# A graph layer with edge groups: the carried row by one product, another order on TensorE, one function table, a shorter bias product

**Profile.** The page is one execution under the profiler, slowest core; times in us unless marked ns, Lnnn a source line. Parts: engine busy times, 40 slices in busy tenths (PEclk is TensorE's granted clock), DMA queues, the critical chain, the costliest instruction groups (busy, mean ns, idle before and its releaser), DMA issues. The chain is left out here.

```text
span 2395.1 us, 46504 instructions
## 1 busy us (share of the span) xinstructions
PE 2087.3 (87%) x12380; PEld 1735.0 (72%) x12380; DVE 1650.8 (69%) x4225; ACT 1240.6 (52%) x2531; POOL 1117.1 (47%) x1149
## 2 busy tenths in 40 slices
PE   3658999999999999999998899927999999999997
PEld 2546677776767676767776555617999999999997
DVE  5657777777778887877786455535666666666665
ACT  2543555555555555555542233315666666666664
POOL 1457666666666666666664014451232222222222
PEclk9877999999999999999998555558999999999998
DMA  7566666666666656666664345547777776776775
GB/s 234 184 201 196 175 174 174 170 176 174 176 174 176 176 169 175 175 173 175 174 178 124 92 136 170 175 130 206 191 190 184 188 194 182 196 191 182 198 185 141
DMA packets 261174, 421.05 MB, mean 176 GB/s; under 512 B 48919, under 2 KB 184542, under 8 KB 260982
## 3 DMA queue, kind: packets, MB, share of 16 engines
q1 hardware_dynamic: 192710, 264.00, 35.6%
q0 software_dynamic: 61984, 149.58, 26.6%
q10 hardware_dynamic: 6416, 6.76, 0.8%
HBM read 348.84 MB, written 73.02 MB: 176 GB/s over the span
## 5 line engine op out<-in xcount | busy, mean ns | idle before, releaser
L396 POOL DMA_INDIRECT edge_G<-node_table,edge_idx x784 | 754.0, 962 | 382.2 <-issue 248.1
L1679 POOL DMA_INDIRECT out_x<-ffn_y,ffn_tags x108 | 199.5, 1847 | 584.5 <-ACT ffn_y L1789 557.5
L918 PE MATMUL edge_O<-edge_G,edge_oh 128*128 128x264 f32 x1568 | 456.7, 452 | 0.0
L918 PEld LDWEIGHTS edge_O<-edge_G,edge_oh 128*128 128x128 f32 x1568 | 343.5, 226 | 69.2
L1692 DVE TENSOR_TENSOR ffn_w_low<-ffn_w_whole,ffn_w_high 128x1368 fp32r<-128x1368 f32 x165 | 265.7, 1638 | 25.7 <-ACT ffn_w_high L1775 25.7
L879 PE MATMUL edge_RB<-edge_erw,edge_oht 128*128 128x32 f32 x1582 | 199.0, 279 | 90.9 <-ACT edge_oht L734 90.9
L879 PEld LDWEIGHTS edge_RB<-edge_erw,edge_oht 128*128 128x128 f32 x1582 | 192.9, 198 | 108.1 <-ACT edge_oht L734 57.5
L1775 ACT ACTIVATE ffn_w_high<-ffn_w_whole 128x1368 fp32r<-128x1368 f32 x165 | 228.7, 1386 | 8.2 <-DMA ffn_w_whole<-in_w2T 6.7
L595 DVE TENSOR_TENSOR edge_G<-edge_G,edge_W 128x1792 f32<-128x1792 f32 x112 | 225.6, 2014 | 0.2 <-ACT edge_W L761 0.2
L1807 ACT ACTIVATE ffn_h_high<-ffn_h 114x512 fp32r<-114x512 f32 x162 | 102.5, 633 | 191.0 <-DVE ffn_h L1721 191.0
L1724 DVE TENSOR_TENSOR ffn_h_low<-ffn_h,ffn_h_high 114x512 fp32r<-114x512 f32 x162 | 112.3, 693 | 113.3 <-ACT ffn_h_high L1807 113.3
(11 more groups left out here) (318 smaller groups left out, 5842.0 us busy)
## 6 DMA issues: line engine op xcount, KB each, us to landing
edge_dstb<-in_dst_cols SPq DMA_DIRECT2D x114, 448.0 KB
ffn_w_whole<-in_w1T SPq DMA_DIRECT2D x56, 684.0 KB, 4.8
ffn_w_whole<-in_w3T SPq DMA_DIRECT2D x56, 684.0 KB, 6.4
ffn_w_whole<-in_w2T SPq DMA_DIRECT2D x56, 684.0 KB
aggregate<-edge_osum SPq DMA_DIRECT2D x112, 132.0 KB
ffn_xr<-rows_by_expert SPq DMA_DIRECT2D x56, 258.0 KB, 2.8
edge_G<-node_table,edge_idx POOLq DMA_INDIRECT x784
node_table<-edge_G POOLq DMA_DIRECT2D x50, 144.0 KB, 2.4
```

The costliest lines, as they stand in the source:

```text
L396: pool.indirect_dma_start(G[:, b, t, :], None, table, bass.IndirectOffsetOnAxis(idx[:, half, b, t:t + 1], 0)).then_inc(gathered[b], 16)
L918: pe.matmul(pO[c][:, 0:AGG], oh[:, c, t, :], G[:, b, t, 0:AGG], start=(t == 0), stop=False)
L1679: pool.indirect_dma_start(out, bass.IndirectOffsetOnAxis(tags[:, b, tt, 0:1].bitcast(I32), 0), y[:, b, tt, :], None, bounds_check=NODES - ...
```

**Timings so far.**

| | us |
|---|---|
| time before, median of 3 (lowest to highest) | 2396.16 (2390.42 to 2397.61) |
| the profiled execution's own time | 2396.99 |
| its span | 2395.1 |
| TensorE busy (matmul) | 2087.3, 87% |
| VectorE busy | 1650.8, 69% |
| ScalarE busy | 1240.6, 52% |
| GpSimd busy | 1117.1, 47% |
| granted TensorE clock, mean of the span | 0.876 |

**Computes.**

```python
def reference(x, src, dst, edge_attr_16, edge_attr_4, ...):     # x 6250 x 256, 100000 edges sorted by dst
    xn = _layernorm(x)
    x = x + gnn(xn, ...) + mix(xn)
    return x + ffn(_layernorm(x))                                # 8 experts, top 2

# gnn: 8 heads of 32
    feat_src = (feat @ W_n).reshape(N, H, D)
    e = leaky((left[src] + right[dst] + em_e) / 3.0)
    a = exp(e - segment_max(e, dst)[dst]); a = a / segment_sum(a, dst)[dst]
    rst = segment_sum(feat_src[src] * a[:, :, None], dst)
# mix: 8 heads of 64
    k, v = instance_norm(k), instance_norm(v)
    dots = einsum('bhnd,bhne->bhde', k, v)
    out = einsum('bhnd,bhde->bhne', q, dots) / N
    return out @ w_out.T + b_out
```

**Change tried.**

- Node stage: moments run three tiles ahead, the low half is taken from the SBUF copy of the turned tile; most of the index work on VectorE moves from ahead of the node tiles to behind them, while the centring of the key-value weights moves into the node tiles. The clearing of the aggregate is issued behind the node tiles.
- One ScalarE table that holds logarithm and exponential is loaded once ahead of the groups.
- The carried row: the factor of eight heads is spread to 128 partitions by one product with a row of ones, the whole sums are scaled by it on VectorE, and one product with the indicator column adds the last row of them to row 0 of the next sums. The earlier extraction products (two on TensorE) are gone.
- Order on TensorE: the values or the keys of a node tile, and half of the key-value products, now stand between the turning of the ends and the scores of the next group; the one-hot columns on ScalarE are made two groups ahead.
- The mixing matrix is made within the last groups of the loop and not between two of them.
- The bias is added as a product of 33 rows in float32r (its high part in row 0 and its low part in row 32) and not of one row in f32.

```diff
--- before.py
+++ after.py
...
-        fd, fac, cs = sb("fd", [1, 2, H]), sb("fac", [1, 2, H]), sb("cs", [1, 2, AGG])
+        fd, fac, cs = sb("fd", [1, 2, H]), sb("fac", [P, 2, H]), sb("cs", [P, 2, AGG])
+        ones_row, bias_in = sb("ones_row", [1, P]), sb("bias_in", [33, DIM])
-        pR, pB, pS = pRB[:, 0:ET * HT], pRB[:, ET * HT:ET * HT + 4 * H], pRB[0:1, ET * HT + 4 * H:ET * HT + 5 * H]
-        pA, pC = pAC[0:H, 0:2 * P], pAC[0:1, 2 * P:2 * P + DIM]
+        pR, pB, pA = pRB[:, 0:ET * HT], pRB[:, ET * HT:ET * HT + 4 * H], pAC[0:H, 0:2 * P]
+        p_shift = [pAC[:, 2 * P + c * H:2 * P + c * H + H] for c in range(2)]
...
+            sp.dma_start(wq[:, :, :], w_q.rearrange("(k p) n -> p k n", p=P)).then_inc(mix_weights, 16)
+            sp.dma_start(wo[:, :, :], w_oT.rearrange("(k p) n -> p k n", p=P)).then_inc(mix_weights, 16)
+            sp.wait_ge(blank, 2)
+            for k in range(2):
+                sp.dma_start(bias_in[32 * k:32 * k + 1, :], b_out).then_inc(mix_weights, 16)
...
...
+            load_targets(2, 0, 1)
             sp.wait_ge(cleared, 16)
 
             def four_groups(i):
                 for b in range(4):
                     g, c, u = 4 * i + b, b % 2, 2 * i + b // 2
-                    load(g + 2, c, u + 1)
+                    load_targets(g + 3, 1 - c, u + c + 1)
+                    load_features(g + 2, c, u + 1)
                     if not (is_first(i) and b < 2):
                         store(g - 2, c, u - 1)
                     load_penalties(g + 2, c, u + 1)
...
             def low_nodes(t):
                 b = t % 2
-
-                dve.wait_ge(xT_high_ok, t + 1)
+                dve.wait_ge(xT_ok, t + 1)
                 dve.wait_ge(projected, since(t - 1))
-                dve.tensor_tensor(xT_low[:, b, :, :].rearrange("p k n -> p (k n)"), pT[b][:, 0:KC * P],
-                                  xT_high[:, b, :, :].rearrange("p k n -> p (k n)").bitcast(F32), ALU.subtract).then_inc(xT_low_ok, 1)
-
-            for t in range(2):
-                moments(t)
-                normalise(t)
+                dve.tensor_tensor(xT_low[:, b, :, :], xT[:, b, :, :], xT_high[:, b, :, :].bitcast(F32), ALU.subtract).then_inc(xT_low_ok, 1)
+
+            moments(0)
+            moments(1)
+            normalise(0)
+            normalise(1)
+            moments(2)
...
+            dve.memset(one[:, :], 1.0).then_inc(columns_ready, 1)
+
+            dve.wait_ge(scores_folded, 1)
+            for k in range(KC):
+                dve.tensor_copy(wcat[:, k, DIM:WID], pP[0][:, k * 2 * HT:(k + 1) * 2 * HT]).then_inc(wcat_ready, 1)
+            dve.wait_ge(high_weights, 1)
+            dve.tensor_tensor(wcat_low[:, :, :], wcat, wcat_high[:, :, :].bitcast(F32), ALU.subtract).then_inc(low_weights, 1)
+            low_nodes(0)
+
+            w3 = wkv[:, :, :].rearrange("p k (g d) -> p (k g) d", d=MDIM)
+            for t in range(NT):
+                if t == 20:
+                    dve.wait_ge(kv_weights, 16)
+                    dve.tensor_reduce(wmean[:, :], w3, AX.X, ALU.add).then_inc(centre, 1)
+                    dve.wait_ge(centre, 1)
+                    dve.tensor_scalar(wmean[:, :], wmean[:, :], 1.0 / MDIM, None, ALU.mult).then_inc(centre, 1)
+                if t == 23:
+                    dve.wait_ge(centre, 2)
+                    dve.tensor_tensor(w3, w3, wmean[:, :].rearrange("p (g o) -> p g o", o=1).to_broadcast([P, KC * GROUPS, MDIM]),
+                                      ALU.subtract).then_inc(centred, 1)
+                if t == 27:
+                    dve.wait_ge(high_weights, 2)
+                    dve.tensor_tensor(wkv_low[:, :, :], wkv[:, :, :], wkv_high[:, :, :].bitcast(F32), ALU.subtract).then_inc(low_weights, 1)
+                if t == 30:
+                    dve.wait_ge(mix_weights, 64)
+                    then(dve.tensor_copy(bias_parts[:, :], bias_in[:, :]))
+                    then(dve.tensor_tensor(bias_parts[32:33, :], bias_in[32:33, :], bias_parts[32:33, :].bitcast(F32), ALU.subtract))
+                    then(dve.tensor_scalar(ones_33[:, :], zeros[0:33, 0:P], 1.0, None, ALU.add))
+                if t + 3 < NT:
+                    moments(t + 3)
+                if t + 2 < NT:
+                    normalise(t + 2)
+                if t + 1 < NT:
+                    low_nodes(t + 1)
...
+                if front and b % 2 == 0 and key_there:
+                    scale_keys(key_u, key_q)
...
                     dve.wait_ge(tails_up, g + 1)
+                    if not (is_first(i) and b == 0):
+                        dve.wait_ge(fac_ok, g)
                     dve.wait_ge(pens_in[c], 16 * u + 16)
...
                     dve.tensor_tensor(dd[:, c, :], lb[:, c, 1:P + 1], pens[:, c, 1, :], ALU.add).then_inc(d_ok, 1)
+                if back:
+
+                    if not (is_first(ip) and bp < 2):
+                        wait_sums_of_two_before(dve, ip, bp)
+                    dve.wait_ge(fac_ok, gp + 1)
+                    if not (is_first(ip) and bp == 0):
+                        dve.wait_ge(osum_ok[1 - cp], up + cp)
+                    dve.tensor_tensor(cs[:, cp, 0:DIM].rearrange("p (h d) -> p h d", h=H), osum[:, 1 - cp, 0:DIM].rearrange("p (h d) -> p h d", h=H),
+                                      fac[:, cp, :].rearrange("p (h o) -> p h o", o=1).to_broadcast([P, H, GDIM]), ALU.mult).then_inc(cs_ok[cp], 1)
+                    dve.tensor_tensor(cs[:, cp, DIM:AGG], osum[:, 1 - cp, DIM:AGG], fac[:, cp, :], ALU.mult).then_inc(cs_ok[cp], 1)
+                if front:
 
                     if not (is_first(i) and b < 2):
                         wait_sums_of_two_before(dve, i, b)
                     dve.tensor_tensor(oh[:, c, :, :], iota_p.rearrange("p (o n) -> p o n", o=1).to_broadcast([P, ET, P]),
                                       rel[:, ds(g, 1), :].rearrange("p o (t n) -> p (o t) n", n=1).to_broadcast([P, ET, P]),
                                       ALU.is_equal).then_inc(oh_ok[c], 1)
-                if front and kv_there:
+                if front and b % 2 == 0 and low_there:
+                    low_again(low_u, low_q)
+                if front and var_there:
+                    variances(var_u, var_q, 1 - b % 2)
                     if b % 2:
-                        low_again(kv_u, kv_q)
-                    else:
-                        scale_keys(kv_u, kv_q)
-                if back:
-
-                    if not (is_first(ip) and bp < 2):
-                        wait_sums_of_two_before(dve, ip, bp)
-                    dve.wait_ge(fac_ok, gp + 1)
-                    dve.wait_ge(carry_up[1 - cp], up + 1)
-                    if front:
-                        dve.wait_ge(cd_up, g + 1)
-                    dve.tensor_tensor(cs[:, cp, 0:DIM].rearrange("p (h d) -> p h d", h=H), pC.rearrange("p (h d) -> p h d", h=H),
-                                      fac[:, cp, :].rearrange("p (h o) -> p h o", o=1).to_broadcast([1, H, GDIM]), ALU.mult).then_inc(cs_ok[cp], 1)
-                    dve.tensor_tensor(cs[:, cp, DIM:AGG], pS, fac[:, cp, :], ALU.mult).then_inc(cs_ok[cp], 1)
-                if front and b % 2 and var_there:
-                    variances(var_u, var_q)
+                        key_scales(var_u, var_q)
+
 
...
-
...
-                act.activation(xT_high[:, b, :, :].rearrange("p k n -> p (k n)"), turned_b, ACT.Copy).then_inc(xT_high_ok, 1)
-                act.wait_ge(xT_low_ok, t + 1)
+                act.activation(xT_high[:, b, :, :].rearrange("p k n -> p (k n)"), turned_b, ACT.Copy)
+                act.wait_ge(xT_low_ok, since(t - 1))
...
+                if t == 25:
+                    act.wait_ge(centred, 1)
+                    act.activation(wkv_high[:, :, :], wkv[:, :, :], ACT.Copy).then_inc(high_weights, 1)
                 if t + 1 < NT:
                     keep_turned(t + 1)
+                if t + 3 < NT:
+                    deviation(t + 3)
                 keep_projection(t)
 
-            act.wait_ge(ready, 1)
+            act.dma_start(agg_d[0:NP, :].rearrange("(t p) n -> p t n", p=P), zeros[:, 0:AGG].rearrange("p (o n) -> p o n", o=1)
+                          .to_broadcast([P, NT, AGG])).then_inc(cleared, 16)
+            act.preload_act_table_set("natural_log_exp_and_others")
...
-            def squares_and_values(u, q):
-                act.wait_ge(kv_ok, 2 * u + q + 1)
-                act.wait_ge(var_ok, 2 * u + q)
-                for h, p in enumerate((pK, pV)):
-                    act.activation(sq[:, h * INNER:(h + 1) * INNER], p[:, :], ACT.Square).then_inc(sq_ok, 1)
-                act.wait_ge(dots_ok, since(2 * u + q - 1))
+            def values(u, q):
+                act.wait_ge(values_ok, 2 * u + q + 1)
+                act.wait_ge(var_ok, 2 * (2 * u + q))
+                act.activation(sq[:, INNER:KV], pV[:, :], ACT.Square).then_inc(sq_v_ok, 1)
+                act.wait_ge(dots_ok, since(2 * (2 * u + q) - 2))
```

(163 more changed lines are left out.)

161 lines of the change are left out of this document (66 added, 95 removed).

**Predicted.** The prediction took the edge loop as bound by TensorE in program order, VectorE close behind, above a gather floor of 9.0 us a group. Savings of 100 + 20 + 10 = 130 us gave 2266 us, range 2190 to 2345.

**Effect.** Change in run time: -7.6%.

The changed kernel takes 2212.66 us (2207.6 to 2215.66) beside 2393.91 us (2390.42 to 2397.61) of the kernel before in the same runs: ratio 0.9241, 95% interval 0.9216 to 0.9265. That is 181 us less; the prediction had 130 us less.

What follows compares the result with a forecast made beforehand.

Steps and rivals of the forecast that it cites:

- 100 us for the loop: Edge stage: 0.5 + 0.4 = 0.9 us a group saved, about 100 us over 112 groups, nearly reaching the gather floor.
- What bounds the loop: Edge stage: TensorE in program order bounds the 10.2 us group, VectorE close behind; GpSimd's gathers set a 9.0 us floor.
- The one-hot columns: Edge stage: made two groups ahead, they take away perhaps half of TensorE's 0.8 us a group wait before its scores.
- The extraction products: Edge stage: taking the extraction product off TensorE saves 0.7 us a group; a small added product costs 0.2 us.
- The order on TensorE: Edge stage: VectorE waits 1.7 us a group before its scans for the turned ends; no saving of its own was counted.
- The table loads: Edge stage: loads, 38.5 us at one line, leave ScalarE, mostly off the path, though helping the columns come early.
- Combine stage: Short bias product saves 0.8 us a tile, 40 us for 50 tiles; counted as 20 us because scatters have their own pace.
- Node stage: TensorE waits 18.2 us for weights and 45.8 us for normalised tiles; 10 us counted, since index work comes back behind tiles.
- The other side: Edge stage: VectorE's 1.7 us wait grows 0.8 us a group, more than TensorE saves; near 2440 us; slower given 0.09.

**Why the prediction was right on the direction and short on the size.**

The main cause of the measured 181 us is the edge loop, which went from 10.20 to 8.97 us a group, 136 us in all, because the engines wait far less for each other in program order; at 8.97 us seven gathers on GpSimd, 8.7 us, set its pace. The largest single part is the making of the one-hot columns two groups ahead on ScalarE: put alone into the kernel before, it brought the time from 2397.7 to 2315.4 us, 82 us, and taken alone out of the changed kernel it cost 92 us. The prediction added up 100 us for the loop, 20 us for the combine stage and 10 us for the node stage; in the profiled executions they gave 136.2, 30.6 and 18.5 us.

- **What bounds the loop.** The prediction read TensorE in program order as the bound, with VectorE close behind, and the gathers as a floor of 9.0 us. This was right: the loop fell to the pace of the gathers and no further. With one gather in seven left out the kernel took 2167.3 us, 45 us less.

- **The one-hot columns.** The prediction expected half of the 0.8 us wait of the scores to go, 0.4 us a group. This is the term that was mis-sized most: the columns alone, in the kernel before, gave 10.20 - 9.47 = 0.73 us a group, 81 us of the loop. The whole wait went. The columns keep their place on ScalarE, behind the weights of the messages, which in the kernel before waited 2.3 us a group for VectorE; but made two groups ahead they are needed only one turn later.

- **The extraction products.** The prediction counted 0.5 us a group, net, for taking the extraction off TensorE: 0.7 us for its larger product, less 0.2 us for the small new one. That net came out partly by luck: the smaller product that went too, 12.4/59 = 0.2 us, wasn't counted, and the new one takes 20.8/55 = 0.4 us. The size is right where TensorE's time counts (with the columns one group ahead and the table loads back, two products of that size cost 54 us, 0.48 us a group), but in the changed loop they cost nothing: put back, the kernel took 2207.5 us beside 2212.7. So the changed loop didn't need this saving.

- **The order on TensorE.** The prediction named a wait that is gone in the changed kernel, VectorE's 1.7 us a group for the turned ends, and gave it no term of its own. From the kernel with the columns alone, 9.47 us a group, to the changed one, 8.97 us, there are 56 us more. At most some 10 of them belong to the mixing matrix, which is now made within the last groups: the last five steps of the loop took 53.6 us with the columns alone and 43.3 us in the changed kernel. The rest, 46 us or more, wasn't parted. The order on the three engines and the new form of the carried row are enough for it, since with two products of the extraction's size put back the loop still went at 8.96 us a group. That they are needed for it isn't shown: with the columns alone TensorE was busy for 478 of 500 us, so taking the extraction products off it might have brought as much, and no run has only these two changes. Without the columns two groups ahead the same order gains nothing: with columns, table loads and products put back, a group took 10.35 us.

- **The table loads.** The prediction put them mostly off the path; they are. Put back, the kernel took 2214.8 us beside 2212.7.

- **Combine stage.** The prediction estimated 0.8 us a tile for the short bias product, 40 us in all, and counted 20 us, because the scatters have a pace of their own. The stage up to its last scatter gave 30.6 us. The bias takes 0.58 us of TensorE a tile where it took 1.22 us: 0.64 us a tile and 32 us for 50 tiles, so the estimate was somewhat large. The cut to a half was the greater error: nearly all of the 32 us came out, and VectorE's wait for TensorE's sum fell from 98.0 to 69.2 us.

- **Node stage.** The prediction counted 10 us, and 18.5 us were measured. TensorE's wait for the weights went from 18.2 to 3.1 us and that for normalised tiles from 45.8 to 22.3 us, while 13.5 us of waits came up ahead of its projections. The prediction held the term small since the index work comes back behind the tiles; there it was off the path: VectorE, done with it, still waited 12.3 us for the first gathered rows.

- **The other side.** The prediction's rival, that scans waiting for the factor and the turning back behind values or keys would cost more than TensorE saves, didn't come about in the kernel as changed: VectorE's wait ahead of the scans fell to 3.6 us for 55 groups. But long waits of this kind come up where the engines' orders don't match. With the products of the node tile put behind the sums again on TensorE alone, the kernel took 2508.9 us, and with them moved forward on TensorE alone in the kernel before, 2600.0 us.

**What to carry to other kernels.**

Where engines hand work round in a ring, look in the waits for the instruction that another engine needs and that stands in program order behind something which itself waits, and make it one turn earlier: the columns cost no engine any time and gave the most. A move in one engine's order needs the matching move on the engines that produce and read; moved alone it cost 200 to 300 us here. And an engine that is 93% busy (TensorE, 464 of 500 us in the changed loop) need not be the bound: products put back into a loop paced by gathers cost nothing, and cost 0.5 us a group where it wasn't.

**What the runs showed of the hardware.**

A wait of TensorE can cost twice, because its clock may fall behind the wait. In the run with the products behind the sums, the 14 records of one group's sums took 3.35 us; then TensorE stood 2.88 us for VectorE's scan, and the 14 records of the next group's sums took 5.87 us. In the changed kernel they took 3.38 us. (Timeline of TensorE, changed kernel, then that run, then the stretch from 806 to 811 us of that run, with the granted clock in the third place from its end.)

```profile
610.64 3.38 PE L999 MATMUL edge_O<-edge_G,edge_oh 128*128 128x264 f32 x14
```

```profile
796.95 3.35 PE L999 MATMUL edge_O<-edge_G,edge_oh 128*128 128x264 f32 x14
...
805.75 0.37 PE L979 MATMUL edge_AC<-ident,edge_f 128*8 128x128 f32 x1 [2.88 <-DVE edge_f L620]
...
810.23 5.87 PE L999 MATMUL edge_O<-edge_G,edge_oh 128*128 128x264 f32 x14
```

```profile
806.00:811.00 5.00, 5.00 (x22) 4.51 (x21) 4.25 (x9) 3.34 (x8) 3.85 (x5) 0.50 0.47 127
```

The granted clock was 1.00 of full speed ahead of the wait (797 to 803 us) and 0.50 behind it; these are the two levels, 2.4 and 1.2 GHz. Over the loop it was 0.98 in the changed kernel and 0.79 in that run. The Trainium skill, page "TensorE: Matmul & The Clock Gate", section "Part 1: The HAM clock gate", says that the clock is gated by how busy the engine has been, at full or half rate. The trace agrees here, with 1.00 ahead of the wait and 0.50 behind it. It doesn't bear this out in the combine stage of the changed kernel, where the clock was 0.50 from 1260 to 1381 us although TensorE was busy for 108 of these 121 us.

From the kernel before to the changed one the mean record of the sums went from 448 to 400 ns with the clock from 0.92 to 0.98, so a part of the loop's gain may be clock given back by waits that went; no run parts it from the waits themselves.

The gathers keep a pace that nothing in these runs changed. One of 128 rows took 0.96 us on average, with a gap of 0.30 us behind it, in the loop of 8.97 us a group as in the slowest one of 12.05 us, where GpSimd waits for buffers in between.
